# Biases of the dense layers added outside TensorE, and the third gated experts' output biases in one product

### What does this kernel compute?

```
y = o @ W + b
x = x + y
```

```
out = sum over e of combine[token, e] * ((silu(x @ w1[e] + b1[e]) * (x @ w3[e] + b3[e])) @ w2[e] + b2[e])
```

### Which lines change?

Every bias product leaves TensorE. In the dense layers whose result is added to a residual, GpSimd adds the bias, laid out in all 128 partitions, to the residual in one instruction of 128x1024 elements between two blocks: ten such additions. The value bias of the two attentions that have one is added by ScalarE as a column when the turned output is kept, which takes two activations a tile in place of one. In the rotary projection VectorE makes the biases' turned row once and adds it to each tile. In the third gated experts TensorE turns the table of shares (9 x 512) once and multiplies it with all nine bias rows in four products (128x256 each); VectorE adds the result to x ahead of the first second product. Two of the steps of the third experts stand behind the first products of expert 0 and of expert 1. The arrays of the experts' down weights become narrower by the bias row; the row goes into the stage's own weights.

```diff
             i = order.index(name) % 2
-            for engine in (nc.tensor, nc.scalar, nc.vector):
+            for engine in (nc.tensor, nc.scalar, nc.vector, nc.gpsimd):
                 engine.wait_ge(loaded[i], 16 * loads[i])
...
-        def token_rows(src, w, take, row=None, width=D, engine="dve"):
+        def token_rows(src, w, take, width=D, engine="dve"):
             products = []
             for t in range(NT):
                 terms = [(src[:, k, t * P:(t + 1) * P], w[:, k, :]) for k in range(w.shape[1])]
-                if row is not None:
-                    terms.append((ones[0:1, :], row))
                 products.append((terms, P, width, engine if engine != "both" else either(t), take(t)))
             return products
-        def values_by_head(src, w, dst, dh, row=None, engine="both"):
-            return token_rows(src, w, lambda t: by_head_to(dst[:, t, 0, :, 0:dh]), row=row, width=H * dh, engine=engine)
+        def values_by_head(src, w, dst, dh, engine="both"):
+            return token_rows(src, w, lambda t: by_head_to(dst[:, t, 0, :, 0:dh]), width=H * dh, engine=engine)
...
                             act.wait_ge(out_turned, t + 1)
+                            if columns is not None:
+                                for c in range(chunks):
+                                    last = nc.scalar.activation(oT[:, c, t * P:(t + 1) * P], ps[:, 6, (2 + c) * P:(3 + c) * P],
+                                                                ACT.Identity, bias=columns[:, c:c + 1])
+                                last.then_inc(out_kept, 1)
+                                return
                             nc.scalar.activation(
...
                     def _(pe):
+                        def turn_combine():
+                            pe.wait_ge(combine_ready, 1)
+                            for t in range(NT):
+                                last = pe.transpose(ps[0:count, 4 + t, D:D + P],
+                                                    combine[:].rearrange("p (e t) -> p t e", t=NT)[:, t, :], ident[:])
+                            last.then_inc(combine_turned, 1)
+                        def biases():
+                            pe.wait_ge(combine_kept, 1)
+                            for t in range(NT):
+                                last = pe.matmul(ps[:, 4 + t, D:2 * D], combineT[:, t, :], down_bias, start=True, stop=True)
+                            last.then_inc(biases_ready, 1)
                         def first_product(e, slot, turn_, first):
...
                                 last.then_inc(raw_ready, 1)
+                            if down_bias is not None and first:
+                                (biases if slot else turn_combine)()
                         def second_product(e, slot, turn_, first):
+                            if down_bias is not None and first:
+                                pe.wait_ge(biases_added, 1)
                             pe.wait_ge(down_low, e + 1)
...
                                                         hidl[0:w, slot, c, rows], wdh[slot][0:w, cols],
-                                                        wdl[slot][0:w, cols], c == 0, not bias and c == chunks - 1)
-                                if bias:
-                                    last = pe.matmul(ps[:, 4 + t, 0:D], ones[0:1, :],
-                                                     wd[slot][0:1, chunks * D:(chunks + 1) * D],
-                                                     start=False, stop=True)
+                                                        wdl[slot][0:w, cols], c == 0, c == chunks - 1)
                                 last.then_inc(down_ready, 1)
...
                             low(chunks - 1)
+                            if down_bias is not None and first and slot == 0:
+                                dve.wait_ge(combine_turned, 1)
+                                dve.tensor_copy(combineT[:], ps[0:count, 4:8, D:D + P]).then_inc(combine_kept, 1)
+                            elif down_bias is not None and first:
+                                dve.wait_ge(biases_ready, 1)
+                                dve.tensor_tensor(x[:], x[:], ps[:, 4:8, D:2 * D], ALU.add).then_inc(biases_added, 1)
+                                dve.wait_ge(biases_added, 1)
...
                             link(dve.memset(shared, 1.0))
+                        if down_bias is not None:
+                            dve.sem_inc(combine_ready, 1)
                         in_order(first_product, second_product, dve.Fori)
...
                                 last = pe.matmul(ps[:, 2 + t % 2, 0:D], xT[:, k, t * P:(t + 1) * P], wv[:, k, :],
-                                                 start=(k == 0), stop=not biases and k == KC - 1)
-                            if biases:
-                                last = pe.matmul(ps[:, 2 + t % 2, 0:D], ones[0:1, :], w("bv", 1), start=False, stop=True)
+                                                 start=(k == 0), stop=(k == KC - 1))
                             last.then_inc(values_ready, 1)
...
                     def _(dve):
+                        def by_cosine(dst, src):
+                            return dve.tensor_tensor(dst.rearrange("p (q n) -> p q n", q=2),
+                                                     src.rearrange("p (q n) -> p q n", q=2),
+                                                     w("cos").unsqueeze(1).broadcast_to([P, 2, D]), ALU.mult)
+                        if biases:
+                            for e in range(2):
+                                dve.tensor_tensor(pairs(offset[:], e), pairs(w("bqk"), 1 - e), table("sin", e), ALU.mult)\
+                                    .then_inc(offset_part, 1)
+                            by_cosine(part[:], w("bqk")).then_inc(offset_part, 1)
+                            dve.wait_ge(offset_part, 3)
+                            dve.tensor_tensor(offset[:], offset[:], part[:], ALU.add).then_inc(offset_part, 1)
+                            dve.wait_ge(offset_part, 4)
                         for t in range(NT):
...
                                                   ALU.mult).then_inc(turned_by, 1)
-                            dve.tensor_tensor(straight[:, t % 2, :].rearrange("p (q n) -> p q n", q=2),
-                                              rows.rearrange("p (q n) -> p q n", q=2),
-                                              w("cos").unsqueeze(1).broadcast_to([P, 2, D]), ALU.mult)\
-                                .then_inc(turned_by, 1)
+                            by_cosine(straight[:, t % 2, :], rows).then_inc(turned_by, 1)
+                            if biases:
+                                dve.wait_ge(turned_by, per * t + 2)
+                                dve.tensor_tensor(crossed[:, t % 2, :], crossed[:, t % 2, :], offset[:], ALU.add)\
+                                    .then_inc(turned_by, 1)
...
+        def add_to_mid(t):
+            return plus(mid[:, t, :], mid[:, t, :])
+        def bias_on_pool(dst, src, row):
+            nc.gpsimd.tensor_tensor(dst[:], src[:], row.unsqueeze(1).broadcast_to([P, NT, D]), ALU.add)
...
                     m_ = weights(name + "_mlp")
-                    rows_to_norms(token_rows(oT, w.chunks("li1_w", 4), lambda t: plus(mid[:, t, :], inner[:, t, :]),
-                                             row=w("li1_b", 1)),
+                    rows_to_norms(token_rows(oT, w.chunks("li1_w", 4), add_to_mid),
                                   [(mid, xn, (), None)], [(xT, m_("ln3_g"), m_("ln3_b"))], pool=first_pool)
                     fetch_next(name + "_mlp")
+                    bias_on_pool(mid, mid, m_("li3_b"))
                     li2 = m_.chunks("li2_w", KC)
                     dense([([(li2[:, k, m * P:(m + 1) * P], xT[:, k, :]) for k in range(KC)], P, N, "act",
                             activated(hT[:, m, :], ACT.Gelu, m_("li2_b")[:, m:m + 1])) for m in range(4 * KC)], **aside)
                     if name == "a1":
                         weights_here("a2")
-                    rows_to_norms(token_rows(hT, m_.chunks("li3_w", 4 * KC), lambda t: plus(mid[:, t, :], mid[:, t, :]),
-                                             row=m_("li3_b", 1)), norms, turned, pool=last_pool)
+                    rows_to_norms(token_rows(hT, m_.chunks("li3_w", 4 * KC), add_to_mid), norms, turned, pool=last_pool)
...
                           pool=context_z.first_rows, dve=context_z.other_statistics, act=context_z.deviations)
+                    bias_on_pool(mid, inner, w("li1_b"))
                     self_attention(qT, kT, v, oT, HP ** -0.5, HP, maskT=w("later"))
...
                           + values, pool=count_column)
-                self_attention(qT, kT, v, oT, dh ** -0.5, dh)
-                rows_to_norms(token_rows(oT, w.chunks("wo", KC), finish, row=w(out_row, 1)), norms, [(xT, None, None)],
-                              pool=first_split)
+                bias_on_pool(after, before, w(out_row))
```

(81 more changed lines are left out.)

12 lines of the change are left out of this document (7 added, 5 removed).

### What did one profiled run look like?

The page is one execution under the profiler, slowest core; times in us unless marked ns, Lnnn a source line. Parts: engine busy times, 40 slices in busy tenths (PEclk is TensorE's granted clock), DMA queues, the critical chain, the costliest instruction groups (busy, mean ns, idle before and its releaser), DMA issues. The chain is left out here.

```text
span 2371.1 us, 42159 instructions
## 1 busy us (share of the span) xinstructions
PE 2126.9 (90%) x15112; PEld 1783.4 (75%) x15112; DVE 1378.1 (58%) x2694; ACT 1121.6 (47%) x2248; POOL 489.7 (21%) x402
## 2 busy tenths in 40 slices
PE   4775999999887998579899999987989999999898
PEld 1553999999545885267699999956758999997577
DVE  6453777777325444731577777734446777775366
ACT  1232666666322442321466666523336666664244
POOL 2222222221011430100322222011322222220034
PEclk9687999999895998689999999997989999999789
DMA  4144010100031213421110100002211101000022
GB/s 204 31 187 156 30 43 30 43 28 0 36 141 44 79 60 132 182 110 61 74 43 30 43 28 28 0 16 71 78 73 43 44 29 42 28 14 0 18 70 80
DMA packets 32315, 145.34 MB, mean 61 GB/s; under 512 B 3760, under 2 KB 9136, under 8 KB 28848
## 3 DMA queue, kind: packets, MB, share of 16 engines
q1 hardware_dynamic: 32176, 143.53, 16.7%
HBM read 126.90 MB, written 13.90 MB: 59 GB/s over the span
## 5 line engine op out<-in xcount | busy, mean ns | idle before, releaser
L1001 ACT ACTIVATE pTh<-ps 128x512 fp32r<-128x512 f32 (+1 forms) x768 | 354.0, 520 | 384.0 <-PE ps L901 381.9
L1059 DVE TENSOR_TENSOR pTl<-ps,pTh 128x512 fp32r<-128x512 f32 (+1 forms) x768 | 415.7, 582 | 129.1 <-ACT pTh L1001 128.9
L601 PE MATMUL ps<-pTh,ch 128*128 128x256 f32 (+1 forms) x1248 | 383.4, 307 | 2.3 <-DVE pTl L1059 2.3
L602 PE MATMUL ps<-pTl,ch 128*128 128x256 f32 (+1 forms) x1248 | 348.3, 279 | 0.0
L603 PE MATMUL ps<-pTh,cl 128*128 128x256 f32 (+1 forms) x1248 | 348.1, 279 | 0.0
L601 PE MATMUL ps<-cTh,qh 128*128 128x512 f32 (+2 forms) x768 | 276.8, 360 | 15.2 <-POOL ql L855 8.1
L603 PE MATMUL ps<-cTh,ql 128*128 128x512 f32 (+2 forms) x768 | 269.1, 350 | 0.0
L602 PE MATMUL ps<-cTl,qh 128*128 128x512 f32 (+2 forms) x768 | 268.5, 350 | 0.0
L1046 DVE TENSOR_REDUCE top<-ps 128x1 f32<-128x802 f32 x192 | 189.4, 986 | 110.8 <-PE ps L603 110.8
L601 PEld LDWEIGHTS ps<-pTh,ch 128*128 128x128 f32 (+1 forms) x1248 | 235.1, 188 | 16.2 <-DVE pTl L1059 12.3
L602 PEld LDWEIGHTS ps<-pTl,ch 128*128 128x128 f32 (+1 forms) x1248 | 235.7, 189 | 0.0
(11 more groups left out here) (344 smaller groups left out, 3675.5 us busy)
## 6 DMA issues: line engine op xcount, KB each, us to landing
w<-l1f_w_in SPq DMA_DIRECT2D x16, 1024.0 KB, 8.4
raw<-ctxT_in SPq DMA_DIRECT2D x16, 801.0 KB, 4.3
raw<-ctx_in SPq DMA_DIRECT2D x14, 832.0 KB, 4.4
wg<-l0f_guide_in SPq DMA_DIRECT2D x10, 704.0 KB, 5.2
z<-ctx_in SPq DMA_DIRECT2D x8, 832.0 KB, 12.8
z<-z SPq DMA_DIRECT2D x8, 832.0 KB, 11.7
keys<-ctx_in SPq DMA_DIRECT2D x8, 832.0 KB, 10.5
zT<-zT SPq DMA_DIRECT2D x8, 801.0 KB, 14.7
```

What stands on the lines that cost most here:

```text
L601: pe.matmul(out, high, moving_high, start=start, stop=False)
L602: pe.matmul(out, high, moving_low, start=False, stop=False)
L1001: nc.scalar.activation(pTh[0:w, PARTS[g][0]:PARTS[g][0] + n, slot, :], ps[0:w, turned_bank[slot][g], 0:n * P].rearrange("p (k r) -> p k r" ...
L1059: dve.tensor_tensor(pTl[0:w, at, slot, :], ps[0:w, turned_bank[slot][g], 0:n * P].rearrange("p (k r) -> p k r", r=P), pTh[0:w, at, slot, : ...
```

### How long did it take before?

| | |
|---|---|
| Median of 3 runs | 2368.74 us (2363.06 to 2372.01) |
| Profiled execution, its own time | 2372.82 us |
| Its span | 2371.1 us |
| TensorE (PE) busy | 2126.9 us, 90% of the span |
| TensorE weight loads (PEld) | 1783.4 us, 75% |
| VectorE (DVE) busy | 1378.1 us, 58% |
| ScalarE (ACT) busy | 1121.6 us, 47% |
| GpSimd (POOL) busy | 489.7 us, 21% |
| Mean granted TensorE clock | 0.922 of full speed |

### What was predicted before the run?

TensorE was taken to bound the kernel where the change acts; 2368.7 less 20 (third experts) and 31 (dense bias products), plus 7 given back, made about 2325 us, range 2306 to 2347.

### Did it help?

Change in run time: -2.3%.

| | before | after |
|---|---|---|
| Median | 2369.07 us of 4 runs (2363.06 to 2372.01) | 2313.77 us of 4 runs (2311.91 to 2315.53) |
| Ratio | | 0.977, 95% interval 0.9749 to 0.979 |
| Span of the profiled execution | 2371.1 us | 2312.3 us |

The account below looks back on a forecast made before the run.

Parts of the forecast that it names:

- the last expert's tail: Third gated experts: VectorE's normalisation chain holds the last expert's end, so some 2 us of the 26 us stay.
- the table's products: Third gated experts: four small transposes and four products like the old ones come in place, costing 3 us.
- a new wait: Third gated experts: TensorE waits for VectorE's addition to x, behind the second expert's gating; 3 us allowed.
- The 0.7 us: Third gated experts: a bias product among split products costs about 0.7 us; thirty-six of them are 26 us.
- the price of their products: Dense stages: 52 bias products at 0.6 us each, 31 us, since VectorE takes over as the bound in some stages.
- what comes in their place: Dense stages: second activation, rotary offset row and longer last tile give back about 5 us, GpSimd's additions 2 us.
- two like it: Two stages like the fourth layer's output projection: each was to win the same 4 us, about 1.1 us a tile.
- Its reservation: Dense stages: VectorE takes over as the bound in some of them, so 0.6 us is taken for each product.
- GpSimd's ten additions: Beside attention or dense work: they should be hidden, some slowing VectorE, 2 us.
- The way to the other side: Third gated experts: TensorE fed less densely falls to half clock, adding up to 60 us, kernel near 2385 us; slower 0.02.

### Why was the prediction right, and where its terms were off?

**The main cause.** The kernel took 55.3 us less because 88 small products left the engine that bounded almost every stage in which they stood. The kernel before without these products, and with nothing in their place, was 74.5 us faster, 0.85 us a product; doing their work elsewhere gave 18.6 us of it back. The kernel before with only the third experts changed was 20.4 us faster, the one with only the dense layers changed 35.0.

Not all of the 0.85 us is the products' own. In the profiled execution without them, 69.7 of the 80.4 us gained lie in the stages that had them, 0.79 us a product, and 10.8 us in stages that had none and kept all their instructions. The granted clock differs between these two executions (0.922 and 0.934 in the mean).

**A bias product is not small to TensorE.** It has one row, but takes two weight loads and two matmuls like any other fp32 product: in the trace of before 0.18 us a load and 0.37 to 0.48 us a matmul for 1x128 and 1x256, against 0.19 and 0.38 us for 128x128 and 128x256. In a projection at full clock it held TensorE 0.63 us, while eight matmuls of four 128-row products beside it took 1.82 us (629.13 to 630.95, 0.455 a product). The Trainium skill, page "TensorE: Matmul & The Clock Gate", section "LDWEIGHTS (loading the stationary operand)", says that a load's time goes by its columns and not by the contraction rows; these two loads agree.

**The third experts: forecast 20 us, measured 20.4, and the closeness is luck.** The forecast took 0.7 us for a product among split products, 26 us for 36 of them, 2 us that stay at the last expert's tail, 3 us for the table's products and 3 us for a new wait. That makes 18 us and not 20: the 2 us of the tail were left out of the sum. The interval of the 20.4 us is 16 to 29, and the stage itself fell by 22.7 us in that run, while others grew by their clock.

The 0.7 us is borne out by the trace of before: at 33 of the 36 products the split products around them start 0.83 us apart, where 0.12 is usual, and the last three stood at half clock. What the whole stage shows depends on its clock. With its 36 products it took 121.1 us in the kernel before and 116.5 in the kernel with only the dense layers changed (18.7 and 10.3 us of it at half clock). With the table of shares in their place it took 98.6, 98.3 and 96.6 us in three kernels (19.8, 16.4 and 10.6 at half clock), and with nothing in place 91.4 (12.9). So the products were worth 25 to 30 us and the replacement costs 5 to 7; the forecast's 26 and 6 lie inside. In the changed kernel 4.2 us of the replacement lie between the first matmul of the shares' product and the first second product, 2.17 of them idle behind VectorE's addition to x, where 3 us of wait were forecast.

**The dense layers: forecast 24 us net, measured 35.0. The mis-sized term is the price of their products.** The forecast gave each of the 52 products 0.6 us (31 us), on the ground that VectorE would take over as the bound in some stages, and 7 us to what comes in their place. With all products left out and nothing in place, the stages that had these 52 were 40.0 us shorter in the profile, 0.77 us a product. So this term was 9 us short. What comes in their place took 7.7 us back in the kernel with only the dense layers changed, close to the 7, but not in the parts that were forecast: 3.2 us in the same stages, where 5 were put down to ScalarE's second activation and the rotary projection, and 4.5 us in the late values behind GpSimd's additions, where 2 were allowed. The rest of the 11 us is of the size of the clock's changes in stages that had no product to lose.

The step that made the price too low is what was taken off it for VectorE. In the trace of before the 52 products hold TensorE for about 43 us, from the start of one to the start of what follows at once: 32 at full clock for 0.63 us, four of twice the width in the rotary projection for 1.05, and 16 at half clock for 1.15. (The forecast read 1.26 us for the last, up to VectorE's start at 2256.20; TensorE's own next matmul starts at 2256.09.) The forecast took 12 us off; the stages together gave 40.0, a part of it by their clock. Eight of the ten projections with a bias stood at half clock for 3 us or more. The fourth layer's output projection gave 5.4 us and the third layer's 3.8, where the forecast had 4 for the first and for two like it. Its reservation did hold in one stage, the first layer's inner attention output, with two normalisations and a scale and shift on VectorE, and half the clock throughout. The forecast did not name its two like stages; this one has four products at half clock as the fourth layer's has, and it won 0.1 us. Busy time by engine, before and then after:

```profile
736.40:761.90 25.50, 14.83 (x33) 7.92 (x33) 16.48 (x44) 4.98 (x14) 7.14 (x4) 0.50 0.00 0
```

```profile
715.10:740.40 25.30, 9.91 (x25) 6.06 (x25) 17.37 (x44) 5.03 (x14) 7.25 (x4) 0.50 0.00 0
```

TensorE lost 4.9 us of work and the stretch shown 0.2: VectorE was the bound there already.

The clock moved as well. Over the profiled executions TensorE stood at half clock for 367.7 us before, 336.2 after, 322.0 with only the dense layers changed, and 301.6 with no bias product and nothing in place (summed from the records of the granted clock). Part of that is only that stages at half clock became shorter. But with no bias product at all, the stages that never had one, and kept all their instructions, were together 10.8 us shorter as well. With only the dense layers changed they were 5.6 us shorter, the two late values left out. This is one profiled execution of each kernel, and single stages moved both ways by up to 5 us.

One stage can be looked at more closely, the output projection of the first layer's second cross attention. It went from 20.5 to 13.6 us. With its four products put back into the changed kernel it took 18.5, of which the products themselves held TensorE for 3.1 us; the other 3.9 of the 7.0 us went with the clock. How much of the 0.77 us a product is the clock's gain in the other stages stays open.

**What comes in place.** The forecast held GpSimd's ten additions to be hidden but for 2 us by which they would slow VectorE. At eight of them no delay showed that the clock does not cover. Two are not hidden, and by another path than the one forecast: ahead of the late values they delay a fill that the whole block waits for, 2.1 and 2.3 us, and both stages went back to their old length when the addition was left out. The rotary projection gave 5.8 us: its eight products had cost 1.05 and 0.63 us (685.78 to 686.83 and 687.89 to 688.52 in the timeline of before), 6.7 in sum, so about 1 us went back (with nothing in place the stage gave 7.4, at a somewhat higher clock).

**The way to the other side did not come.** The feared fall of the third experts to half clock did not happen: the granted clock was 0.90 in the whole stage after, against 0.92 before.

### What carries over to other kernels?

A bias of 256 columns as a row of ones on TensorE costs more than a whole 128-row term of the product (0.455 us at full clock): 0.63 to 0.71 us at full clock and 1.15 at half; where TensorE bounds the stage, put the bias into the residual beforehand on an idle engine, or into one product with all biases outside the loop. Look at the granted clock of each stage before a price is carried from one stage to another, and at which engine already bounds it: the stage with two normalisations gained nothing. Take off a price for another engine's bound only in the stages whose rows show that bound. Work given to an idle engine "between blocks" stands ahead of that engine's next work, so it is free only if nobody waits for what that engine does first.

### What did the runs show of the hardware?

- The same instructions in the same stage, the first rotary projection, took 25.2 and 29.7 us in two kernels that differ only much later, at a granted clock of 0.93 and 0.78. A difference of a few microseconds in one TensorE-bound stage of one profiled execution shows nothing without its clock.
- GpSimd's addition of 128x1024 fp32 took 2.35 us, VectorE's of the same shape (one operand in PSUM) 1.22. The Trainium skill, page "GPSIMD Engine Reference", section "Key points", calls VectorE about twice as fast for elementwise work; the two rows agree.
